# A routed MLP stage transposed onto units, with each tile's weights loaded from memory, and sums of the last layers moved between engines

**Trace summary.** The page is one execution under the profiler, slowest core; times in us unless marked ns, Lnnn a source line. Parts: engine busy times, 40 slices in busy tenths (PEclk is TensorE's granted clock), DMA queues, the critical chain, the costliest instruction groups (busy, mean ns, idle before and its releaser), DMA issues. The chain is left out here.

```text
span 2191.8 us, 40082 instructions
## 1 busy us (share of the span) xinstructions
PE 1648.1 (75%) x10498; PEld 1312.3 (60%) x10498; DVE 1270.3 (58%) x3866; ACT 943.2 (43%) x2414; POOL 1063.3 (49%) x1051
## 2 busy tenths in 40 slices
PE   2999984039990799399976665999689977864882
PEld 1777763027770598299964443777567756753771
DVE  5999965128996767555558774332752218721552
ACT  1444432213330544044448652666565535621440
POOL 3999920734441800011100076776536776477764
PEclk9999975569996899699989666999889998975996
DMA  9970020511112611200013012222312223121533
GB/s 210 283 163 2 2 67 15 165 33 45 53 44 77 195 28 23 89 2 2 2 55 96 5 53 69 80 78 69 107 28 74 80 89 90 53 78 54 173 110 129
DMA packets 203401, 168.13 MB, mean 77 GB/s; under 512 B 46306, under 2 KB 177823, under 8 KB 201659
## 3 DMA queue, kind: packets, MB, share of 16 engines
q1 hardware_dynamic: 179803, 115.87, 20.8%
q0 software_dynamic: 23392, 49.71, 6.7%
HBM read 91.83 MB, written 78.59 MB: 78 GB/s over the span
## 5 line engine op out<-in xcount | busy, mean ns | idle before, releaser
L2372 POOL DMA_INDIRECT dram_F_rows<-Z_XM,Z_F_rows x128 | 123.8, 967 | 161.8 <-DVE Z_F_rows L2331 121.8
L783 POOL TENSOR_TENSOR all_X<-all_X,all_L_ffn_bo 128x128 f32<-128x128 f32 x64 | 29.1, 455 | 323.2 <-DVE D_lnb L120 323.2
L2610 POOL DMA_INDIRECT dram_F_result<-Z_y,Z_place x144 | 142.6, 990 | 87.9 <-ACT Z_y L2580 50.5
L2755 POOL DMA_INDIRECT dram_H_result<-Z_y,Z_place x144 | 141.2, 980 | 76.6 <-DVE Z_y L2741 43.1
L2595 DVE TENSOR_TENSOR Z_act_h<-Z_h,psum 128x341 f32<-128x341 f32 x144 | 73.5, 511 | 178.3 <-PE psum L2523 161.6
L2372 POOL DMA_INDIRECT dram_H_rows<-Z_XM,Z_H_rows x128 | 122.8, 960 | 44.0 <-issue 41.6
L1595 POOL DMA_INDIRECT dram_B_result<-B_y,B_place x80 | 78.4, 981 | 131.9 <-DVE B_y L1582 90.3
L116 DVE BATCH_NORM_STATS2 all_STATS<-all_X 128x6 f32<-128x128 f32 x512 | 119.7, 283 | 35.7 <-DVE all_X L409 10.3
L2543 PEld LDWEIGHTS psum<-Fw_w_down,Z_hT 128*128 128x128 f32 (+1 forms) x864 | 111.5, 195 | 34.3 <-issue 15.0
L2543 PE MATMUL psum<-Fw_w_down,Z_hT 128*128 (+1 forms) x864 | 125.0, 282 | 8.6 <-ACT Z_y L2580 8.2
L2734 DVE TENSOR_TENSOR Z_h<-psum,Hw_b_down 128x128 f32<-128x128 f32 x144 | 40.2, 290 | 153.7 <-PE psum L2685 65.1
(11 more groups left out here) (428 smaller groups left out, 4927.8 us busy)
## 6 DMA issues: line engine op xcount, KB each, us to landing
dram_F_rows<-all_blank SPq DMA_DIRECT2D x1, 9504.0 KB, 56.1
dram_H_rows<-all_blank SPq DMA_DIRECT2D x1, 9504.0 KB, 77.8
Z_xt<-dram_F_rows SPq DMA_DIRECT2D x72, 132.0 KB, 2.3
Z_xt<-dram_H_rows SPq DMA_DIRECT2D x72, 132.0 KB, 2.3
D_w<-in_L_ffn_Wr POOLq DMA_DIRECT2D x8, 1024.0 KB, 5.3
Z_part<-dram_F_result SPq DMA_DIRECT2D x32, 256.0 KB, 3.5
Z_part<-dram_H_result SPq DMA_DIRECT2D x32, 256.0 KB, 4.1
dram_B_rows<-all_blank SPq DMA_DIRECT2D x1, 5200.0 KB, 32.4
```

Source lines behind the costliest of these rows:

```text
L2372: pool.indirect_dma_start(self.rows.rearrange("n c -> (n c)").unsqueeze(1), bass.IndirectOffsetOnAxis(ap=self.ROWS[:, t, k:k + 1], axis=0) ...
L2610: pool.indirect_dma_start(self.result, bass.IndirectOffsetOnAxis(ap=self.place[v][:, t % 2:t % 2 + 1], axis=0), self.y[u][:, t % 2, :], No ...
L2755: pool.indirect_dma_start(self.result, bass.IndirectOffsetOnAxis(ap=self.place[v][:, i:i + 1], axis=0), self.y[u][:, i, :], None, bounds_c ...
```

**Old kernel.**

- median of 3 runs: 2197.02 us (2194.38 to 2201.93)
- profiled execution: its time / span of the core: 2193.61 / 2191.8 us
- busy: PE / PEld / DVE / ACT / POOL: 1648.1 / 1312.3 / 1270.3 / 943.2 / 1063.3 us
- granted TensorE clock, mean: 0.857 of full
- DMA moved: 168.13 MB; HBM read 91.83 MB, written 78.59 MB

**Reference program.**

```python
def _L1_ffn_ref(x, route_id, Wi, bi, Wr, br, Ws, bs, Wo, bo):      # route_id: (64,), one of 16 routes per 128 tokens
    flat = x.reshape(-1, x.shape[-1])
    route = jnp.repeat(route_id, n_tok // route_id.shape[0])
    h = jax.nn.relu(flat @ Wi.T + bi)                              # 128 -> 256
    for l in range(n_layers):                                      # 2 layers, 256 -> 256
        shared = (jnp.einsum('nd,shd->snh', h, Ws[l]) + bs[l][:, None, :]).mean(axis=0)
        routed = jnp.zeros_like(h)
        for e in range(n_experts):
            ye = h @ Wr[l, e].T + br[l, e]
            routed = routed + jnp.where((route == e)[:, None], ye, 0.0)
        h = jax.nn.relu(shared + routed + h)
    out = h @ Wo.T + bo                                            # 256 -> 128
...
def _L3_gnn_ref(H, A, mask, W, b):
...
    return jax.nn.relu(out)                                        # out = A_norm @ (H W + b), masked
...
x = x + _L1_ffn_ref(_layernorm(x, axis=-1), L1_ffn_route_id, ...)
x = x + _L2_gnn_ref(...)
x = x + _L2_ffn_ref(...)
x = x + _L3_gnn_ref(...)
x = x + _L3_ffn_ref(...)
```

**Change tried.** Stage D keeps the layers' units on partitions: the layer's weights are the stationary operand in four 128x128 pieces, the tokens move, and the bias and ReLU are one operation with a bias per partition, in two halves (ScalarE for the first layer, VectorE for the second). The transposes between layers are gone, and so are the broadcast biases and the packed route words. The weights no longer stay in SBUF: in stage C GpSimd stores each combined piece to memory, laid out by route, and in stage D SyncE reads each tile's route and loads that route's weights and biases (128 rows of 1028 fp32) into one of four buffers. In the last block three sums move from GpSimd to VectorE, and the plan's engine and estimate with them; the order of the tasks is planned anew from that.

```diff
+LAYER_COLS = 2 * MID
+TILE_COLS = LAYERS * LAYER_COLS + LAYERS * 2
...
+        self.of_route = nc.dram_tensor("dram_D_weights", (ROUTES, P, TILE_COLS), F32).ap()
...
         def load(i):
             layer, c = pieces[i]
-            pool.dma_start(w[:, layer, c * n:(c + 1) * n, :, :],
-                           self.g_in["L1_ffn_Wr"][:, layer, c * n:(c + 1) * n, :, :]).then_inc(self.w_in[i % 2], 16)
+            if i >= 2:
+                pool.wait_ge(self.stored[i % 2], 16 * (i // 2))
+            pool.dma_start(self.w[i % 2][:, :, :],
+                           self.g_in["L1_ffn_Wr"][:, layer, c * n:(c + 1) * n, :, :].rearrange("p e c f -> p e (c f)")
+                           ).then_inc(self.w_in[i % 2], 16)
 
         pool.dma_start(ws[:, :, :, :], self.g_in["L1_ffn_Ws"]).then_inc(self.shared_in, 16)
         pool.dma_start(eye2[:, :, :], self.g_in["c_eye2"]).then_inc(self.shared_in, 16)
+        pool.dma_start(bias[:, :, :], self.g_in["L1_ffn_br"]).then_inc(self.shared_in, 16)
+        pool.dma_start(self.shared_bias[:, :], self.g_in["L1_ffn_bs"]).then_inc(self.shared_in, 16)
         load(0)
-        pool.wait_ge(self.shared_in, 32)
+        pool.wait_ge(self.shared_in, 64)
         pool.tensor_tensor(ws[:, :, :, :], ws[:, :, :, :], bcast(eye2[:, :, :].unsqueeze(1), [P, LAYERS, 2, MID]),
                            ALU.add).then_inc(self.shared_ready, 1)
-        pool.wait_ge(self.shared_ready, 1)
+        pool.tensor_tensor(bias[:, :, :], bias[:, :, :], bcast(self.shared_bias[:, :].unsqueeze(1), [P, ROUTES, LAYERS * 2]),
+                           ALU.add).then_inc(self.shared_ready, 1)
+        pool.wait_ge(self.shared_ready, 2)
+        pool.dma_start(self.of_route[:, :, LAYERS * LAYER_COLS:TILE_COLS].rearrange("r p c -> p r c"),
+                       bias[:, :, :]).then_inc(self.bias_stored, 16)
         for i, (layer, c) in enumerate(pieces):
             if i + 1 < len(pieces):
                 load(i + 1)
             pool.wait_ge(self.w_in[i % 2], 16 * (i // 2 + 1))
-            ww = w[:, layer, c * n:(c + 1) * n, :, :].rearrange("p e c f -> p e (c f)")
+            w = self.w[i % 2][:, :, :]
             shared = ws[:, layer, :, :].rearrange("p c f -> p (c f)").unsqueeze(1)
-            pool.tensor_tensor(ww, ww, bcast(shared, [P, n, 2 * MID]), ALU.add).then_inc(self.combined, 1)
-
-
-def routed_mlp(nc, g_in, X, STATS, MEAN, R, ident, banks, out_bias, w):
+            pool.tensor_tensor(w, w, bcast(shared, [P, n, LAYER_COLS]), ALU.add).then_inc(self.combined, 1)
+            pool.wait_ge(self.combined, i + 1)
+            dst = self.of_route[c * n:(c + 1) * n, :, layer * LAYER_COLS:(layer + 1) * LAYER_COLS]
+            pool.dma_start(dst.rearrange("r p f -> p r f"), w).then_inc(self.stored[i % 2], 16)
+
+    def all_stored(self, eng):
+        eng.wait_ge(self.bias_stored, 16)
+        for u in range(2):
+            eng.wait_ge(self.stored[u], 16 * LAYERS * W_CUTS // 2)
+
...
-        bX, b0, b1, bT1, b2, bT2, bY = banks[0:7]
+                 "loaded", "ln_ready", "turned", "lnT_ready", "in_done", "h0_ready", "mm1_done", "h1_ready", "mm2_done",
+                 "h2_ready", "out_done", "x_done"))
+        carried, biased, w_in = sc.sem("carried"), sc.sem("biased"), sc.sems("w_in", D_WAYS)
+        bX, b0, b1, b2, bY = banks[0:5]
         block = stack.enter_context(nc.Block())
+
+        def bias_of(k, layer, o):
+            at = LAYERS * LAYER_COLS + 2 * layer + o
+            return wt[k][:, at:at + 1]
 
         @block.sync
         def _(sp):
-            for buf, src in ((route[:, :], g_in["L1_ffn_route_id"]), (digits[:, :], g_in["c_hex_digits"]),
-                             (wi[:, :], g_in["L1_ffn_Wi"]), (bi[:, :], g_in["L1_ffn_bi"]), (wo[:, :, :], g_in["L1_ffn_Wo"])):
+            for buf, src in ((route[:, :], g_in["L1_ffn_route_id"]), (wi[:, :], g_in["L1_ffn_Wi"]),
+                             (bi[:, :], g_in["L1_ffn_bi"]), (wo[:, :, :], g_in["L1_ffn_Wo"])):
                 sp.dma_start(buf, src).then_inc(loaded, 16)
-            for buf, src in ((bs[:, :, :].rearrange("p l f -> p (l f)"), bcast(g_in["L1_ffn_bs"], [P, LAYERS * MID])),
-                             (br[:, :, :, :].rearrange("p l e f -> p (l e f)"),
-                              bcast(g_in["L1_ffn_br"], [P, LAYERS * ROUTES * MID]))):
-                sp.dma_start(buf, src).then_inc(biases_in, 16)
+            weights.all_stored(sp)
+            sp.wait_ge(loaded, 64)
+            for t in range(T):
+                k = t % D_WAYS
+                if t >= D_WAYS:
+                    sp.wait_ge(h2_ready, t - D_WAYS + 1)
+                e = sp.value_load(route[:, t:t + 1], min_val=0, max_val=ROUTES - 1)
+                sp.dma_start(wt[k][:, :], weights.of_route[bass.ds(e, 1), :, :].rearrange("o p f -> (o p) f")).then_inc(w_in[k], 16)
 
         @block.gpsimd
         def _(pool):
@@ -782,25 +800,10 @@
                 pool.wait_ge(ln_ready, t + 1)
                 nc.gpsimd.tensor_tensor(tile_of(X, t), tile_of(X, t), out_bias[:, :], ALU.add).then_inc(biased, 1)
 
-            software_pipeline(pool, [None, add_bias] + [None] * 6, T, D_WAYS)
-
-        class Routes:
-
-
-            def __init__(self, eng):
-                self.eng = eng
-
-            def turn(self, j):
-                self.words = [self.eng.value_load(packed[:, i, bass.ds(j, 1)], min_val=0, max_val=ROUTES ** D_WAYS - 1)
-                              for i in range(2)]
-
-            def of(self, slot, phase):
-                return (self.words[phase == SECOND] >> (4 * ((slot + phase) % D_WAYS))) & (ROUTES - 1)
+            software_pipeline(pool, [None, add_bias] + [None] * 4, T, D_WAYS)
...
-            def layer(n, phase, bank, src, src_ready, bank_read, done):
+            def layer(n, bank, src, src_ready, bank_read, done):
                 def run(t, k):
-                    e = routes.of(k, phase)
+                    if n == 0:
+                        pe.wait_ge(w_in[k], 16 * (t // D_WAYS + 1))
                     pe.wait_ge(src_ready, t + 1)
                     if has(t, 1):
                         pe.wait_ge(bank_read, t)
-                    for c in range(2):
-                        last = nc.tensor.matmul(bank[:, 0:MID], src[k % 2][:, c, :],
-                                                w[:, n, bass.ds(e, 1), c, :].rearrange("p o f -> p (o f)"),
-                                                start=(c == 0), stop=(c == 1))
+                    for o in range(2):
+                        for c in range(2):
+                            at = n * LAYER_COLS + c * MID + o * P
+                            last = nc.tensor.matmul(bank[:, o * P:(o + 1) * P], wt[k][:, at:at + P], src[k % 2][:, c, :],
+                                                    start=(c == 0), stop=(c == 1))
                     last.then_inc(done, 1)
                 return run
 
-            def turn_h(bank, src, src_ready, bank_read, done):
-                def run(t, k):
-                    pe.wait_ge(src_ready, t + 1)
-                    if has(t, 1):
-                        pe.wait_ge(bank_read, t)
-                    for c in range(2):
-                        last = nc.tensor.transpose(bank[:, c * P:(c + 1) * P], src[k % 2][:, c * P:(c + 1) * P], ident[:, :])
-                    last.then_inc(done, 1)
-                return run
-
             def project_out(t, k):
-                pe.wait_ge(h2T_ready, t + 1)
+                pe.wait_ge(h2_ready, t + 1)
                 if has(t, 1):
                     pe.wait_ge(x_done, t)
                 for c in range(2):
                     last = nc.tensor.matmul(bY[:, 0:D], h2T[k % 2][:, c, :], wo[:, c, :], start=(c == 0), stop=(c == 1))
                 last.then_inc(out_done, 1)
 
-            pe.wait_ge(loaded, 80)
-            pe.wait_ge(words_ready, 1)
-            software_pipeline(pe, [None, turn, project_in, layer(0, FIRST, b1, h0T, h0_ready, h1_ready, mm1_done),
-                                   turn_h(bT1, h1, h1_ready, h1T_ready, turned1),
-                                   layer(1, SECOND, b2, h1T, h1T_ready, h2_ready, mm2_done),
-                                   turn_h(bT2, h2, h2_ready, h2T_ready, turned2), project_out],
-                              T, D_WAYS, routes.turn)
+            pe.wait_ge(loaded, 64)
+            software_pipeline(pe, [None, turn, project_in, layer(0, b1, h0T, h0_ready, h1_ready, mm1_done),
+                                   layer(1, b2, h1T, h1_ready, h2_ready, mm2_done), project_out], T, D_WAYS)
...
-            def turn_h(bank, dst, done, readers, ready):
-                def run(t, k):
-                    act.wait_ge(done, t + 1)
-                    if has(t, 2):
-                        act.wait_ge(readers, t - 1)
-                    nc.scalar.activation(dst[k % 2][:, :, :], bank[:, 0:2 * P].rearrange("p (c q) -> p c q", c=2),
-                                         ACT.Relu).then_inc(ready, 1)
-                return run
-
```

(173 more changed lines are left out.)

**Predicted.** The tensor engine was taken to set the time of the steady routed stage; gains of 28 + 15 + 4 + 4 = 51 us, less 3 for stalls, gave 2149 us, range 2115 to 2185, faster at 0.90.

**Effect.** The kernel now needs 2.7% less time.

The changed kernel took 2141.67 us (median of 4 runs, 2131.64 to 2153.12) against 2199.47 us before (median of 4, 2194.38 to 2210.74): ratio 0.9733, 95% interval 0.9679 to 0.9787. That is 58 us less.

A forecast was written before the change was run, and what follows sets the result against it.

The forecast's parts named there:

- The four transposes: Steady routed stage: a layer costs the same both ways, four transposes a tile go, about 0.44 us, 28 us over 64 tiles.
- The stage's start: Start of the routed stage: bias wait, bias sums and packed route words go, one load of some 5 us instead; about 15 us.
- two pipeline steps fewer: Ends of the routed stage: two pipeline steps fewer give about 4 us.
- The strongest way to slower: Routed stage: indexed loads sustain only some 120 GB/s, a tile takes 4.4 us, total about 2253 us; slower overall 0.07.
- the 3 to 4 us estimated: Routed stage: a tile's 526 KB weight load lands 3 to 4 us from issue, a buffer being free some 7 us ahead.
- stalls at the hand-overs: New hand-overs of the changed kernel: 3 us taken off the summed gain for stalls.
- the 2.73 forecast: Steady routed stage: one tile takes 2.73 us after the change, against about 3.17 us before.
- the last block, forecast at 4 us net: Last layers: moving 64 sums from GpSimd to the vector engine shortens side chains and tail, about 4 us net.
- more vector work in stretches already full: Last layers: the cost set against moving 64 sums, a vector sum estimated at 0.7 us alone; included in the 4 us net.
- the stores of the combined weights hide under the group stage: Group stage, ahead of the routed one: it has the time for the stores of combined weights, so no cost was counted.

The follow-up runs named there:

- eight buffers and the stores last: Changed kernel with eight instead of two buffers for the combined weight pieces, all eight stores issued only after the last sum: 2142.10 us, ratio 0.9731 to before.
- eight buffers alone: Changed kernel with eight instead of two buffers for the combined weight pieces, so no load waits for a store: 2146.76 us, ratio 0.9745 to before.

**Why the prediction was right.**

2149 us were forecast with 2115 to 2185, and 2141.67 were measured. The direction, the size and the main cause hold. Two steps missed, and their errors went opposite ways: the last block gave about 11 us more than forecast, and the group stage cost about 11 us that were not in the sum. That these cancel is luck, and the forecast is nearer than its steps were.

**The main cause: the routed stage, from 237.6 us (mean of two traces) to 196.0 us (mean of five that kept the change as it is).** It has two parts.

- *The four transposes.* The prediction said that TensorE sets the time of the steady stage, that a layer costs the same with 256 units moving as with four 128-wide weight pieces stationary, and that only the transposes go, 0.44 us a tile or 28 us. A tile went from 3.17 to 2.79 us (0.38 us, over 64 tiles 24 us), and with four unused transposes a tile put back the stage took 222.9 us, 26.9 more than without. The step holds but for a small term: a layer does not cost quite the same both ways, 0.89 us in eight 128-column records against 0.86 us in four of 256. Twice 0.03 us over 64 tiles is the 4 us missing of 28. The routed stage and the group stage changed alone, with the sums left on GpSimd, gave a ratio of 0.9808.
- *The stage's start.* The prediction gave 15 us for the broadcast biases and the packed route words. From the stage's layer norm to the first operation behind a layer's matmul it was 29.6 us before (896.1 to 925.67, with 9.09 us of waiting for the biases and 8.76 us of summing them), and 13.9 after (907.0 to 920.95, with one wait of 2.26 us for the first weights): 15.7 us. Of these 3.2 us lie ahead of the stage's first matmul, where the route words were packed (10.4 us after the layer norm's start before, 7.2 after), and 12.5 behind it, where TensorE had waited 13.34 us for the biases. The size holds, with the first weights waited for 2.26 us and not some 5; this part is read from the traces, and no run took the biases alone. The further 4 us for two pipeline steps fewer did not show: 24.3 and 15.7 are already 40 of the 40.2 us between the two traces.

**The rival that did not come about.** The strongest way to slower was that the indexed weight loads hold only about 120 GB/s. They held 191 GB/s at a DMA share of 0.64, each landed 3.5 us after its issue, within the 3 to 4 us estimated, and in the whole stage TensorE's layer matmuls waited for weights only at the first tile. The 3 us allowed for stalls at the hand-overs were not needed for them: TensorE had no gap in the steady stage; the 2.79 us a tile in place of the 2.73 forecast cost about as much.

**A step that was mis-sized: the last block, forecast at 4 us net, gave about 15.** With the sums alone moved the kernel ran at a ratio of 0.992 (0.989 to 0.995), and the last block took 1045.6 us (mean of the six traces with the sums on VectorE) against 1060.7 (mean of the two with them on GpSimd). The prediction took the change per sum rightly (1.25 us to 0.69, and the neighbour no longer held at 1.75 us), but set against it "more vector work in stretches already full". That cost does not show: with 64 more operations the vector engine was busy for 511.2 to 512.4 us of the block, against 515.4 and 519.0 before, as operations beside GpSimd's sums no longer last longer. Where the 15 us lie, from the traces: between the first load of the combine and the first dispatch of the last experts' rows the chain took 110.9 and 113.5 us with the sums on GpSimd, and 99.9 to 102.8 in the six others, about 11 us less; from the last load of result parts to the end 17.0 against 11.5 us, 5.5 us; some 3 us between the last dispatch and that load; and about 4 us were given back between the first and the last of those dispatches.

**A step that failed: "the stores of the combined weights hide under the group stage".** This was put at nothing. The stores fit in time, but the group stage went from 187.3 and 187.9 us to 202.7, 194.3 and 198.2, about 11 us more. The stores' traffic itself cost nothing: with loads and stores kept and GpSimd's 4.5 us sums left out, the stage took 187.6 us (one trace). The sums hold the vector engine: a vector operation with both inputs in SBUF that ran beside one ended 0.6 us after it (4.37 us instead of 0.69), one with an input from PSUM took its usual 0.68 us. The Trainium skill has this rule in "SBUF — State Buffer", section "Who interferes with whom": a vector instruction with two SBUF inputs contends with a GpSimd instruction that reads SBUF, one with at most one SBUF input does not (outside the two-port performance modes). This case's trace agrees with both halves, as just told. Before, eight sums ran in 40 us while the stage was filling and were free; now from the third on each piece's load waits for a store, they spread over 80 us, TensorE waits behind the vector engine (3.68 us at one place), and its granted clock is 0.74 in the 40 us from 776 to 816, where the kernel before had 1.00 as far behind its layer norm. The stage's length does not follow the amount of holding up: beside the sums six vector operations lasted over 1.9 us in either kernel, 20.2 us together before and 21.4 after in place of 0.69 each, and in the trace with the unused transposes eight lasted 36.3 us while the stage took 198.2. That the place of the sums in the stage counts is supported by this, not settled: with eight buffers and the stores last the sums ended 6 us later than before and the stage took 192.5 us, 5 us longer; with eight buffers alone the DMA engines were full (share 1.00), the sums ended 74 us in, and it took 201.5 us. How much of the loss is the clock's stays open too: its mean over the stage was 0.91 and 0.89 before, 0.85 in the trace with 202.7 us, and 0.89 and 0.90 in those with 194.3 and 198.2.

**What stays open.** The stage means add up to 41.6 + 15.1 - 10.8 = 46 us, and the medians differ by 58. Executions of one kernel spread over 16 us before (2194 to 2211) and 21 us after (2132 to 2153), the profiled execution of the changed kernel was its slowest, and the group stage alone scattered by 8 us between traces of the same code. In part the other 12 us lie in which execution was profiled: that of the changed kernel was 11.5 us above its median, those of the five variants with four runs each 0.6 to 5.1 us above theirs, and that of the kernel before 5.9 below. The granted clock goes along, as far as four executions tell: in the changed kernel 0.851 of full for the slowest (span 2151.3 us) and 0.863 for the fastest (2129.8 us). What makes the clock differ between executions of one kernel, and in which stage it does, was not found.

**What to carry to other kernels.**

Where TensorE is busy without a gap, count its records and multiply by the cadence: putting the operand that is wanted transposed on the other side of a matmul saves the transposes whole, and the bias becomes a per-partition scalar that needs no broadcast copy. Weights streamed per tile were free here, as a load landed in 3.5 us, within the lead that four buffers give it. Before handing a stage's side work to GpSimd, or spreading it out, look at which vector operations with two SBUF inputs run beside it; that, and not the bytes, was the price here as far as the runs tell.

**What the runs showed of the hardware.**

- fp32 matmuls of 128 moving columns with a new 128x128 weight load each ran at 0.1114 us a record without a gap for 150 us, TensorE's weight loads busy all the time; records of 256 columns took 0.215 us (0.86 us for four), so that the smaller pieces lost 0.03 us a layer.
- A 4.5 us GpSimd sum made a 0.69 us vector operation on two SBUF tiles last 4.37 and 4.88 us, and left two with an input from PSUM at 0.68 us.
- Moving 64 sums of 1.28 us from GpSimd to a vector engine that had been busy for up to 78 of 100 us (from 1800 to 1900 in the kernel before) made the last block shorter by 15 us, and the vector engine's busy time in it did not grow.
